# Constant rows loaded group by group, VectorE's padding and transposed maxima at other steps, and another order of rectangles in the second half

**Profiler page.** One profiled execution on the slowest core, in us unless ns is written; L12 is line 12 of the kernel. 1 busy time (PEld: TensorE's weight loads), 2 busy tenths in 40 slices (PEclk: granted clock), 3 DMA queues, 4 the chain that ended last, 5 costly groups with the idle time before them and its releaser, 6 DMA issues.

```text
span 337.0 us, 6766 instructions; the slowest of 8 cores (330.1 to 337.0 us)
## 1 busy us (share of the span) xinstructions
PE 268.7 (80%) x2720; PEld 203.2 (60%) x2720; DVE 271.2 (80%) x393; ACT 162.2 (48%) x288; POOL 217.7 (65%) x168
## 2 busy tenths in 40 slices
PE   0844088787969999984788899999698987989983
PEld 0611044443645665543687777877687887888871
DVE  2765086889758986579699999999999999999922
ACT  2343054653457775625665564345345544445512
POOL 2002014558594861039999999976899999999700
PEclk9985576999869999995879999999999999999995
DMA  7526948000000000000000000000000000000000
GB/s 161 137 59 114 181 78 286 4 2 2 4 3 3 3 2 2 2 2 0 0 3 1 2 0 2 0 2 0 1 2 0 2 1 2 0 2 0 10 0 8
DMA packets 6222, 9.12 MB, mean 27 GB/s; under 512 B 3056, under 2 KB 5008, under 8 KB 5808
## 3 DMA queue, kind: packets, MB, share of 16 engines
q1 hardware_dynamic: 5616, 7.96, 10.6%
q10 hardware_dynamic: 576, 0.74, 0.9%
HBM read 6.57 MB, written 0.13 MB: 20 GB/s over the span
## 4 chain that ended last, share of the span: by engine, by line
DVE 26%; PE 17%; issue 10%; ACT 2%; DVEq 0%; POOL 0%; POOLq 0%
PE ps L1413 13%; DVE b_ev_ring L1272 13%; DVE b_p_ring L1223 11%; PE ps L616 2%; ACT b_p_ring L1366 1%; PE ps L1430 1%; PE ps L617 1%; PE ps L576 0%; DVE s_bn L476 0%; PE ps L511 0%; DVE s_g L555 0%; DVE b_low L662 0%; DVE b_m L661 0%; DVE s_oh L429 0%; DVE x_all L581 0%
## 5 line engine op out<-in xcount | busy, mean ns | idle before, releaser
L1314 POOL TENSOR_TENSOR b_p_ring<-b_p_ring,b_m 128x2048 f32<-128x2048 f32 (+7 forms) x48 | 156.4, 3300 | 7.4 <-DVE b_p_ring L1223 7.3
L1366 ACT ACTIVATE b_p_ring<-b_p_ring 128x2048 f32<-128x2048 f32 (+7 forms) x48 | 66.3, 1409 | 45.1 <-POOL b_p_ring L1314 45.1
L1029 DVE TENSOR_REDUCE a_blocks_max<-ps 128x4 f32<-128x512 f32 x96 | 62.9, 684 | 25.8 <-PE ps L833 21.5
L1413 PE MATMUL ps<-k_first,b_ev_ring 128*128 128x128 f32 (+3 forms) x576 | 73.1, 278 | 10.4 <-DVE b_ev_ring L1272 10.1
L1223 DVE TENSOR_TENSOR b_p_ring<-ps,b_key 128x2048 f32<-128x2048 f32 (+7 forms) x48 | 79.3, 1657 | 0.9 <-PEq L673 0.6
L1272 DVE TENSOR_TENSOR b_ev_ring<-b_p_ring,ps 128x2048 f32<-128x2048 f32 (+7 forms) x48 | 78.8, 1653 | 0.7 <-ACT b_p_ring L1366 0.7
L1413 PE MATMUL ps<-k_first,b_p_ring 128*128 128x128 f32 (+3 forms) x576 | 73.4, 279 | 5.0 <-ACT b_p_ring L1366 5.0
L1413 PEld LDWEIGHTS ps<-k_first,b_ev_ring 128*128 128x128 f32 (+3 forms) x576 | 63.6, 138 | 15.6 <-DVE b_ev_ring L1272 14.1
L1413 PEld LDWEIGHTS ps<-k_first,b_p_ring 128*128 128x128 f32 (+3 forms) x576 | 64.0, 138 | 8.7 <-ACT b_p_ring L1366 5.7
L1016 ACT ACTIVATE a_ex<-ps 128x512 f32<-128x512 f32 (+1 forms) x96 | 45.1, 489 | 49.4 <-PE ps L879 36.5
L833 PE MATMUL ps<-rk,rq 128*128 128x512 bf16 x80 | 34.4, 442 | 24.7 <-DMA rk<-in_rk_rows 11.0
(11 more groups left out here) (153 smaller groups left out, 210.8 us busy)
## 6 DMA issues: line engine op xcount, KB each, us to landing
rk<-in_rk_rows SPq DMA_DIRECT2D x8, 256.0 KB, 7.7
k_wqkv<-in_wqkv SPq DMA_DIRECT2D x1, 2048.0 KB, 10.9
rk_all<-rows_k SPq DMA_DIRECT2D x12, 96.0 KB, 4.8
a_x_keys<-in_x_keys SPq DMA_DIRECT2D x2, 256.0 KB, 6.5
k_wo<-in_wo SPq DMA_DIRECT2D x1, 512.0 KB, 10.9
k_small<-in_small ACTq DMA_DIRECT2D x1, 419.5 KB, 7.8
rk_all<-rows_k SPq DMA_DIRECT2D x12, 32.0 KB, 4.8
k_halves<-in_halves SPq DMA_DIRECT2D x1, 352.0 KB, 10.2
```

The lines of the kernel that those rows point to most:

```text
L1029: nc.vector.tensor_reduce(blocks_max[:, g % 2, u], item_bank(i).rearrange("p (h c) -> p h c", h=4), X, ALU.max).then_inc(item_taken.sem, 1)
L1314: nc.gpsimd.tensor_tensor(pc, pc, over_rows(m[:, half].rearrange("p i h -> p (i h)"), c), ALU.subtract).then_inc(shifted.sem, 1)
L1366: nc.scalar.activation(pc, pc, ACT.Exp).then_inc(exp_done.sem, 1)
L1413: last = nc.tensor.matmul(ps[0:width, bank, b // IB * P:(b // IB + 1) * P], rows[:, r, b:hi].rearrange("p i h -> p (i h)"), k["ident"][:], ...
```

**Old kernel.**

| part of the profile | value |
|---|---|
| time of the profiled execution | 339.18 us |
| its span, slowest core (core 1) | 337.0 us |
| spans of the 8 cores | 330.1 to 337.0 us |
| 0 to 21.4 us (`phase_a1`): busy PE, DVE, ACT | 8.4, 11.3, 6.6 us |
| 30.3 to 41.4 us: busy PE; share of DMA engines; granted clock | 0.11 us; 1.02; 0.50 |
| 41.4 to 50.4 us: busy PE, DVE; granted clock | 7.8, 7.0 us; 0.71 |
| 75 to 147 us: busy PE, DVE | 65.6, 54.7 us of 72 |
| 236 to 290 us: busy PE, DVE, POOL | 46.3, 53.9, 52.7 us of 54 |
| 313 to 325 us: busy PE, DVE, POOL | 11.99, 7.6, 5.1 us of 12 |

**Computes.**

```python
# attention A: x is (2, 1024, 128); 32 query/key heads of 4 channels, 16 value heads of 8
qkv = layernorm(x) @ w_attn
att = softmax(where(causal, (q * hd ** -0.5) @ k.T / sqrt(hd), -inf))
att = att[:, :, 0] - lambda_full * att[:, :, 1]
out = att @ v
out = out * rsqrt(mean(out * out) + EPS) * gamma * (1 - LAMBDA_INIT)
x = x + out @ w_proj

# feed-forward F (twice): straight product, and one of four low-rank pairs chosen by a router
x = x + base(layernorm(x)) + routed(layernorm(x))

# attention B, per position, between 64 channels of each of 16 heads
scores = Q[..., :, None] * K[..., None, :]          # (16, 64, 64) for each position
w = softmax(where(key > query, -inf, scores))
x = x + (w * V).sum(-1) @ Wo + bo
```

**Change tried.** Three of the constant-row loads (groups 2 to 4) are issued in `phase_a1`, and each later group gets its own semaphore, so that TensorE waits for the rows of the group it needs only. One third of the key spreads of chunk 1 is issued in `phase_a1` too, and ScalarE takes the first parts of the second half earlier there. In `phase_first` VectorE pads after blocks 0 and 1 of a run, not 1 and 3; the transposed maxima of the next run come at block 2, not 3, of the short runs; two pads go from GpSimd to VectorE. In `phase_second` the rectangles of the second half come in another order: queries 32, 28, 4, 24, 20, 16, 12, 8 where it was 32, 4, 28, 8, 24, 12, 20, 16.

```diff
-FIRST_ROWS_LOADED = 2
+FIRST_ROWS_LOADED, SECOND_ROWS_LOADED = 2, 5
...
             sp.dma_start(x_all[:], a["x_own"]).then_inc(small_loaded, 16)
+            for n in range(FIRST_ROWS_LOADED, SECOND_ROWS_LOADED):
+                sp.dma_start(rk[M_ROW:, n], a["rk_rows"]).then_inc(later_rows[n], 16)
...
             spread_part(sp, rk_all, rows_k, TERM_K, 2, 0, FT * P, 0, keys_spread[0])
+            spread_part(sp, rk_all, rows_k, TERM_K, 0, 1, FT * P, 0, keys_spread[1])
...
             spread_part(act, rq, rows_q, TERM_Q, 0, 0, OH, 0, queries_spread[0])
+            first_of_keys(1)
+            first_of_queries(1)
             act.wait_ge(q_second.sem, 1)
             spread_part(act, rq, rows_q, TERM_Q, 1, 0, OH, 0, queries_spread[0])
             act.wait_ge(q_third.sem, 1)
             spread_part(act, rq, rows_q, TERM_Q, 2, 0, OH, 0, queries_spread[0])
-            first_of_keys(1)
-            first_of_queries(1)
...
-            if g + 1 < RUNS and at == (4 if blocks_of(g) == NB else 3):
+            if g + 1 < RUNS and at == (4 if blocks_of(g) == NB else 2):
                 here.append(("rows", g + 1, 0))
...
-                pe.wait_ge(pool_padded.sem, 3 * (g - GROUPS + 1))
+                n = group_of(g)
+                pe.wait_ge(pool_padded.sem, 2 * (n + 1) if n < 2 else 3 * n + 1)
+                if n < 2:
+                    pe.wait_ge(vector_padded.sem, 18 + n)
...
-        POOL_PADS = [(p, hh) for p in range(GROUPS, RUNS) for hh in range(3)]
-        PADS_DONE = [0, 0, 0, 1, 2, 3, 4, 6, 9, 12, 15, 18, 21, 24, 24, 24]
+        POOL_PADS = [(p, hh) for p in range(GROUPS, RUNS) for hh in range(2 if p < GROUPS + 2 else 3)]
+        PADS_DONE = [0, 0, 0, 1, 2, 3, 4, 6, 9, 12, 15, 18, 21, 22, 22, 22]
...
-            for part in range(3):
+            for part in (1, 2):
                 spread_part(sp, rk_all, rows_k, TERM_K, part, 1, FT * P, 0, keys_spread[1])
             for part in range(3):
                 spread_part(sp, rq, rows_q, TERM_Q, part, 1, P, 0, queries_spread[1])
-            for n in range(FIRST_ROWS_LOADED, GROUPS):
-                sp.dma_start(rk[M_ROW:, n], a["rk_rows"]).then_inc(later_rows, 16)
+            for n in range(SECOND_ROWS_LOADED, GROUPS):
+                sp.dma_start(rk[M_ROW:, n], a["rk_rows"]).then_inc(later_rows[n], 16)
...
-                    if g == FIRST_ROWS_LOADED:
-                        pe.wait_ge(later_rows, 16 * (GROUPS - FIRST_ROWS_LOADED))
+                    if FIRST_ROWS_LOADED <= g < GROUPS:
+                        pe.wait_ge(later_rows[g], 16)
...
-                if (g, at) == (2, 2):
+                if (g, at) == (2, 0):
...
-                if (g, at) == (5, 2):
+                if (g, at) == (5, 0):
...
-                    if g + 3 < GROUPS and at in (1, 3):
-                        pad(g + 3, at // 2)
+                    if g + 3 < GROUPS and at in (0, 1):
+                        pad(g + 3, at)
+                    if g == 5 and at in (0, 1):
+                        pad(GROUPS + at, 2)
...
-    for j in range(0, FIRST // 2, ROWS):
-        CH += [(1, j, FIRST - j), (1, FIRST - ROWS - j, ROWS + j)]
+    CH += [(1, j, FIRST - j) for j in (0, 4, 28, 8, 12, 16, 20, 24)]
```

More of the change, by code:

```diff
@@ L110, in constants_before_roots, with phase_a1 @@
     const_step.next(0)
-def phase_a1(nc, a, x_all, k, rows_q, rows_k, rq, rk_all, rk, v1, t32, const_step, exps_done, small_loaded, loaded_rows, queries_spread, keys_spread):
+def phase_a1(nc, a, x_all, k, rows_q, rows_k, rq, rk_all, rk, v1, t32, const_step, exps_done, small_loaded, loaded_rows, later_rows, queries_spread, keys_spread):
     S = NB // FT
@@ L667, in pool_maxima, with phase_first @@
         pool.wait_ge(self.m_ready.sem, self.m_ready.at(it, half + 1))
-def phase_first(nc, a, ps, t32, rows_q, rows_k, rq, rk_all, rk, v1, o_all, k, small, second, const_step, exps_done, small_loaded, loaded_rows, queries_spread, keys_spread):
+def phase_first(nc, a, ps, t32, rows_q, rows_k, rq, rk_all, rk, v1, o_all, k, small, second, const_step, exps_done, small_loaded, loaded_rows, later_rows, queries_spread, keys_spread):
     with ExitStack() as ctx:
@@ L695, in phase_first @@
         large_loaded = sem("large_loaded")
-        later_rows = ctx.enter_context(nc.semaphore("a2_later_rows"))
         bias_step = sem("bias_step", 5)
@@ L1572, in build @@
         exps_done = Count(ctx_a.enter_context(nc.semaphore("exps_done")), 4)
+        later_rows = [ctx_a.enter_context(nc.semaphore(f"later_rows{n}")) for n in range(GROUPS)]
         loaded_rows = ctx_a.enter_context(nc.semaphore("loaded_rows"))
         small_loaded = ctx_a.enter_context(nc.semaphore("small_loaded"))
-        phase_a1(nc, a, x_all, k, rows_q, rows_k, rq, rk_all, rk, v1, t32, const_step, exps_done, small_loaded, loaded_rows, queries_spread, keys_spread)
+        phase_a1(nc, a, x_all, k, rows_q, rows_k, rq, rk_all, rk, v1, t32, const_step, exps_done, small_loaded, loaded_rows, later_rows, queries_spread, keys_spread)
         ps = ctx.enter_context(nc.psum_tensor("ps", [P, 8, 512], F32))
-        phase_first(nc, a, ps, t32, rows_q, rows_k, rq, rk_all, rk, v1, o_all, k, small, second, const_step, exps_done, small_loaded, loaded_rows, queries_spread, keys_spread)
+        phase_first(nc, a, ps, t32, rows_q, rows_k, rq, rk_all, rk, v1, o_all, k, small, second, const_step, exps_done, small_loaded, loaded_rows, later_rows, queries_spread, keys_spread)
         ctx_a.close()
```

**Outcome.** New time over old: 0.9366, so faster.

The kernel takes 316.33 us after the change (median of 4 runs, 315.99 to 317.48), against 337.99 us before (336.77 to 339.15); the ratio is 0.9366, 95% interval 0.9324 to 0.9407. That is 21.7 us less, where 13.8 were forecast. The profiled execution took 317.48 us, with spans of 311.7 to 315.6 us over the cores; core 0 is now the slowest.

A forecast was written before the change was run, and what follows sets the result against it. The prediction took TensorE's row wait as removable, the later runs bound by waits on engines, not transfers. From 337.8 us, minus 10.5 (rows), 1.5 (maxima, first phase) and 3 (end), plus 1 (border), gave about 324 us, range 319 to 330.

The forecast's parts named there:

- the term for the work inside the runs: First phase and runs: earlier transposed maxima and ScalarE's earlier second half in the first phase add 1 to 2 us.
- The term for the new order of rectangles: End of last tile: 8 queries last in place of 16, about 3 us go; 1 us given back between tiles.
- The wait for constant rows: First run: TensorE's 11.04 us wait for group 2's rows; about 10.5 us go and should reach the end.
- The counter-case: Three early loads hold up key spreads, another wait replaces the 11 us, tiles' border costs 2 us more: about 339 us.
- One detail: Group 2's product would be released last by ScalarE's last pad of that group, starting near 30.5 to 31 us.

The follow-up runs named there:

- run 0: Not an experiment: first of TensorE's 16 runs, each on one group of heads; ScalarE's copy of its sums starts at 46.2 us before the change, 36.1 after.
- run 6: Not an experiment: TensorE's run numbered 6, counting from 0; from its copy to run 9's 23.1 us on core 2 before, 20.9 with GpSimd's two pads moved.
- run 10: Not an experiment: TensorE's run numbered 10, counting from 0; its copy of sums ends the ten spacings that the study lists from run 0.
- run 8: Not an experiment: TensorE's run numbered 8, counting from 0; before, its sums are copied at 92.91 us on the core that kept its clock, 97.41 on the slowest.
- run 9: Not an experiment: TensorE's run numbered 9, counting from 0; before, its sums are copied at 100.08 us on the core that kept its clock, 106.74 on the slowest.

**Why the prediction was wrong.**

The change saved 21.7 us, where 13.8 were forecast (324 us, range 319 to 330), and the time of 316.3 us lies 2.7 us under the range. The direction and the item forecast as the largest were right. The step that failed is the term for the work inside the runs (a run is TensorE's work on one group of heads; there are 16): 1 to 2 us, with the moved pads (keys multiplied by a mask per head) put at nothing, where these steps gave 12.0 us. The term for the new order of rectangles, a net gain of 2 us, was wrong too and gave nothing; it hid part of the miss, since without it the forecast would have been farther off.

**The wait for constant rows: right.** The forecast was that about 10.5 of the 11.04 us that TensorE waited for group 2's rows would go, and would reach the end. With the early loads and a semaphore for each group as the only edits, the kernel took 329.8 us against 338.9, a ratio of 0.9696 or 10.3 us. The difference of the medians is 9.0 us. About two thirds need no earlier load: with a semaphore for each group alone, and the loads issued where they were, the kernel took 332.5 us against 338.9, ratio 0.9796 or 6.9 us. The counter-case, that the early loads hold up the key spreads, cost almost nothing there: TensorE's first maximum product (the scores whose maxima a later run needs) moved from 22.1 to 22.3 us (medians of the cores). One detail was otherwise: ScalarE's last pad of group 2 was to be what the product waits for, at 30.5 to 31 us. After the change group 2's first product starts at 29.0 to 32.0 us on the eight cores (37.5 to 41.5 before) and waits for nothing: it follows TensorE's own work.

**Pads, transposed maxima and the first phase: the step that failed.** The earlier transposed maxima and ScalarE's earlier work in the first phase were priced together at 1 to 2 us, and the pads, which the change moves in two ways, were not priced at all. With only the pads, the transposed maxima and two small side steps moved as in the change the kernel took 326.9 us against 338.9, a ratio of 0.9646 or 12.0 us: at least as much as the early loads. Half is VectorE's pads: done after blocks 0 and 1 instead of 1 and 3, and nothing else changed, they gave 6.1 us (332.1 against 338.5). The second pad used to follow the last maximum of a run, and the next run's first maximum product started 0.1 us behind it, having waited 0.62 to 0.86 us, four times on one core. The other half is GpSimd's: two of its 24 pads given to VectorE, and nothing else changed, gave 6.1 us (331.9 against 338.5). Three pads in a row took GpSimd 4.64 us, and TensorE's first product of the run came 0.10 us after them, having waited 2.65 us. The transposed maxima, to which the forecast gave the time, were not run alone. The times leave nothing for them and the side steps, give or take 2 us; in the traces, from the end of run 0 to that of run 6 on cores at full clock, they are worth about 1.1 us (27.65 us with VectorE's pads moved alone, 26.52 with all steps). So the size forecast for them may have been right; the pads were what was missing.

The hint stood on the page before: TensorE's idle time before the maximum products was 24.7 us, and the wait for rows ended only 11.0 of it. Of the rest 6.3 us lie at the very start, before the first products, and 6.3 in five short waits at the head of later runs, which the profile puts down to "issue", that is, to nothing it can name. What they wait for shows in the timeline, as what ended 0.1 us before.

**Those waits also cost clock.** On one core they come to 6.9 us, while the two edits gave 12.2 us on the slowest core. The ends of the runs show the difference (marked by ScalarE's copies of their sums, from run 0 to run 10). On the core that held its clock at 1.00 from 50 to 100 us they lay 60.0 us apart before and 53.9 with all steps moved: 6.1 us. On the other seven they lay 62.5 to 65.6 us apart, and 53.9 to 55.6 with the steps moved: 7.5 to 11.6 us, core by core. From 85 to 100 us the granted clock was 0.73 to 0.89 on seven of the eight cores before, and 1.00 on all eight with GpSimd's two pads moved. From ScalarE's copy of run 8's sums to that of run 9's it was 7.2 us on the core that kept its clock (92.91 to 100.08) and 9.3 us on the slowest core (97.41 to 106.74). From 50 to 100 us the clock was 0.84 to 0.93 on the seven cores before, and 0.97 to 1.00 on all eight with the steps alone. After the change the clock is 1.00 on all cores from 36 to 100 us, and the slowest core lies 2.7 us above the median one, where it was 4.6. The clock did not recover with the removal of the long wait alone: with only the early loads it was still 0.81 to 0.93 on seven cores from 42 to 92 us.

**The end of the last tile and the border: wrong.** A gain of 3 us was forecast for a smaller last rectangle, with 1 us given back at the border of the tiles. With only the order changed the kernel took 338.0 us against 338.9, ratio 0.9986 (0.9955 to 1.0016). The last exponential is shorter, but from the end of GpSimd's last shift to TensorE's last sum it is 6.8 us before and after. TensorE was busy for 11.99 of the 12 us from 313 to 325 us before, so it was the limit, and its transposes are as many in any order. That it gets its large rectangles earlier does not help an engine that has no idle time to fill. At the border of the tiles, and in the last half, the new order cost 0.5 and 0.7 us, and it gained 0.8 us between them (medians of the cores).

**The main cause,** then: TensorE, which takes its work in order, waited at the head of a run for the operand of the run two ahead. It waited once for transfers (10.3 us by the early loads and their semaphores alone) and in several runs behind it for the last pad (12.0 us by the moved steps alone, the lost clock with it); the ratios of the two, 0.9696 and 0.9646, multiply to 0.9353, against 0.9366 for the whole change.

What the change does in the first phase beside the loads was not tried alone. There the work ends earlier (GpSimd's first instruction behind it starts at 20.63 us on the slowest core after, 21.46 before), but the first maximum product starts later (median 22.8 us, 22.1 before): it waits for spreads, the copies of keys and queries into the operands, on the slowest core after for 7.5 us, on the slowest before for 4.9. What this costs stays open.

**What to carry to other kernels.**

Take an in-order engine's idle time before one group apart completely: what the longest wait doesn't cover may be many short ones with one common cause, and together worth more. Put work that releases the next stage as early in the stage as its inputs allow, and take it off an engine that ends last, even if that is only two instructions of 24. Before shortening the last pieces of a pipeline, look which engine works off the end; if it has no idle time there, as here, a new order of the same pieces has nothing to shorten.

**What the runs showed of the hardware.**

Six loads of 256 KB issued in one burst, from 28.6 to 31.1 us, landed one after the other: the first 3.6 us after its issue, the last 8.5 us after its own, so about 7 us apart. TensorE, which needed only the first, waited 8.8 to 11.0 us on the eight cores with one semaphore for all six, and 2.5 to 4.2 us with one for each. The Trainium skill, page "DMA: Bandwidth & Descriptors", section "Why a DMA increments its semaphore by 16 and not by 1", says "One semaphore per in-flight slot, not one per stream", there for correct data; here a semaphore for each load was worth 6.9 us of time.

A pad (96x512, bf16, one tensor times one factor per row) took GpSimd 1.56 us, ScalarE 0.71 us and VectorE 0.34 us, so two pads cost VectorE 0.7 us and took 3.1 us from GpSimd. The Trainium skill, page "GPSIMD Engine Reference", section "Engine selection", puts GpSimd roughly at line rate for elementwise work with one input; for this one it took 4.6 times VectorE's time, and the measurement decides.

TensorE's granted clock fell towards its lower level (1.2 of 2.4 GHz) on seven of eight cores behind two waits, of 1.1 and of 2.4 to 2.7 us, with other work between them; the eighth core kept its clock through the same waits. In the other kernels with these waits the same stretch lost clock on some or all cores (with VectorE's pads alone moved, on four of eight). With the two pads moved none lost it.
